# Routing the second mixture tile by tile inside the attention before it

## The diff under test

Routing of the second mixture starts in round 7 of the attention and handles two tiles a round, so that blocks 0 and 1 are routed and block 2 transposed when the attention ends. The normalisation of both the attention's and the router's input moves from VectorE to ScalarE, as scale and offset of one activation, with the offset computed on GpSimd. The addition of the attention's output to x moves from VectorE to GpSimd. GpSimd sends the rows of block 0 in the last two rounds and those of the other blocks as their places are known; padding is sent once the counts are known, ahead of the list of tiles. Block 3 has its logits computed from plain f32 copies in step 1 of the shared expert, and its split halves are made in steps 6 and 7. The diff, cut to its core:

```diff
-PREP_FROM = (7, 6)
+PREP_FROM = 7
+ROUTE_FROM = 7
...
+        def place_at(j):
+
+            first = PAIRS * VW + TPB * 2 * E if j < 2 else 0
+            return bank[1 if j < 2 else 5][:, first:first + TPB * E].rearrange("p (t e) -> p t e", t=TPB)
+
+        def stage_of(j, i):
+
+            return i - TPB * j - ROUTE_FROM
...
-            sp.wait_ge(ids_ready, 1)
+            sp.wait_ge(pads_ready, 1)
...
             sp.wait_ge(slab_split, SHARED_SLABS)
+            sp.wait_ge(ids_ready, 1)
...
-                pool.tensor_tensor(rstd[:, ln, t], var_eps[:, ln, t], minus_half[:, t], ALU.pow).then_inc(rstd_ready[ln], 1)
+                if ln < 2:
+                    pool.tensor_tensor(rstd[:, ln, t], var_eps[:, ln, t], minus_half[:, t], ALU.pow) \
+                        .then_inc(rstd_ready[ln], 1)
+                else:
+                    below = offset[:, ln - 2, t]
+                    pool.tensor_scalar(below, mean_var[:, ln, t, 0], -1.0, None, ALU.mult)
+                    chain(pool.tensor_tensor(rstd[:, ln, t], var_eps[:, ln, t], minus_half[:, t], ALU.pow))
+                    pool.tensor_tensor(below, below, rstd[:, ln, t], ALU.mult).then_inc(rstd_ready[ln], 1)
...
+            def add_attention(t):
+                pool.wait_ge(att_norm, t + 1)
+                pool.tensor_tensor(x[:, t, :], x[:, t, :], onorm[:, t % 2], ALU.add).then_inc(att_added, 1)
+
+            def send_rows(j, first, last):
+                pool.wait_ge(idx_ready, j + 1)
+                for t in range(TPB * j + first, TPB * j + last):
+                    for k in range(TOPK[1]):
+                        pool.indirect_dma_start(
+                            region_d, bass.IndirectOffsetOnAxis(ap=place_idx[:, t, k:k + 1], axis=0),
+                            row_buf[:, t, :], None).then_inc(rows_out[j], 16)
+
             norm_scale(2, 0)
             for t in range(NT):
                 if t % TPB == 1 and t // TPB + 1 < NBLK:
                     norm_scale(2, t // TPB + 1)
-                if t >= PREP_FROM[1] and (t - PREP_FROM[1]) % TPB == 0:
-                    norm_scale(3, (t - PREP_FROM[1]) // TPB)
+                if t >= ROUTE_FROM and (t - ROUTE_FROM) % TPB == 0:
+                    norm_scale(3, (t - ROUTE_FROM) // TPB)
 
                 pool.wait_ge(smax_ready, t + 1)
                 sc = probs[:, t % 2].rearrange("p (h k) -> p h k", h=HEADS)
                 mx = smax[:, t % 2].unsqueeze(2).broadcast_to([P, HEADS, S])
                 pool.tensor_tensor(sc, sc, mx, ALU.subtract).then_inc(shifted, 1)
+                if t >= 2:
+                    add_attention(t - 2)
                 if t in (3, 4):
                     split_slab(t - 3)
+                if t >= NT - 2:
+                    send_rows(0, 2 * (t - NT + 2), 2 * (t - NT + 2) + 2)
+            for t in range(NT - 2, NT):
+                add_attention(t)
             norm_scale(3, NBLK - 1)
             split_slab(2)
-
-            for j in range(NBLK):
-                pool.wait_ge(idx_ready, j + 1)
-                for t in range(TPB * j, TPB * (j + 1)):
-                    for k in range(TOPK[1]):
-                        pool.indirect_dma_start(
-                            region_d, bass.IndirectOffsetOnAxis(ap=place_idx[:, t, k:k + 1], axis=0),
-                            row_buf[:, t, :], None).then_inc(rows_out[j], 16)
+            for j in range(1, NBLK):
+                send_rows(j, 0, TPB)
...
+            def normalise(ln, t):
+                if t % TPB == 0:
+                    act.wait_ge(rstd_ready[ln], t // TPB + 1)
+                if ln == 2:
+                    at_least(act, tr_done[2], t - 1)
+                act.activation(xn_of(ln, t), x[:, t, :], ACT.Identity, bias=offset[:, ln - 2, t:t + 1],
+                               scale=rstd[:, ln, t:t + 1]).then_inc(xn_ready[ln], 1)
+
+            def last_copy(t):
+                act.wait_ge(last_done, t + 1)
+                act.copy(xT_last[:, t], bank[4 + t % 2][:, 0:D].rearrange("p (k n) -> p k n", k=DK)) \
+                    .then_inc(last_evac, 1)
+
+            for t in range(2):
+                normalise(2, t)
             queries(0)
             for i in range(NT + 2):
+                stages = [(j, stage_of(j, i)) for j in range(NBLK - 1)]
                 if i >= 2:
                     j = i - 2
                     act.wait_ge(pT_done, j + 1)
                     at_least(act, pv_done, j - 1)
                     act.copy(probsT[:, j % 2], psum[:, 2:4, :].rearrange("p k n -> p (k n)")).then_inc(pT_evac, 1)
-                if i + 1 < NT:
-                    queries(i + 1)
+                for j, m in stages:
+                    if m in (1, 2):
+                        high(3, TPB * j + 2 * (m - 1))
+                    if m == 4:
+                        router_exp(3, j)
                 if 1 <= i <= NT:
                     act.wait_ge(shifted, i)
                     act.activation(probs[:, (i - 1) % 2], probs[:, (i - 1) % 2], ACT.Exp).then_inc(probs_ready, 1)
-                if PREP_FROM[1] <= i:
-                    prepare(3, 0, i - PREP_FROM[1])
+                if i + 2 < NT:
+                    normalise(2, i + 2)
+                if i + 1 < NT:
+                    queries(i + 1)
+                for j, m in stages:
+                    if m in (0, 1):
+                        for t in range(2 * m, 2 * m + 2):
+                            normalise(3, TPB * j + t)
+                    if m in (1, 2):
+                        high(3, TPB * j + 2 * (m - 1) + 1)
                 if i in (2, 3):
                     slab_high(i - 2)
...
-            act.wait_ge(att_added, NT)
+            act.wait_ge(att_norm, NT)
             slab_high(2)
-            for t in range(TPB, 3 * TPB):
-                high(3, t)
-            for j in (1, 2):
-                router_exp(3, j)
+            router_exp(3, 2)
+            for t in range(NT - TPB, NT):
+                normalise(3, t)
...
             for i in range(NT + 2):
+                stages = [(j, stage_of(j, i)) for j in range(NBLK - 1)]
+                for j, m in stages:
+                    if m == 6:
+                        row_places(j)
+                    if m in (1, 2):
+                        low(3, TPB * j + 2 * (m - 1))
                 if i < NT:
                     if i + TPB + 2 < NT:
                         tile_stats(2, i + TPB + 2)
-                    if i + 2 < NT:
-                        normalise(2, i + 2)
 
                     dve.wait_ge(s_done, i + 1)
                     at_least(dve, pT_done, i - 1)
...
                     dve.wait_ge(pv_done, j + 1)
                     o = bank[1][:, 0:PAIRS * VW].rearrange("p (h w) -> p h w", w=HD + 1)
                     chain(dve.reciprocal(orec[:, j % 2], o[:, :, HD]))
-                    chain(dve.tensor_tensor(onorm[:, j % 2].rearrange("p (h d) -> p h d", d=HD), o[:, :, 0:HD],
-                                            orec[:, j % 2].unsqueeze(2).broadcast_to([P, HEADS, HD]), ALU.mult))
-                    dve.tensor_tensor(x[:, j, :], x[:, j, :], onorm[:, j % 2], ALU.add).then_inc(att_added, 1)
-                if i >= 2:
-                    tile = i - 2
-                    dve.wait_ge(att_added, tile + 1)
-                    tile_stats(3, tile)
-                if PREP_FROM[1] <= i:
-                    prepare(3, 0, i - PREP_FROM[1])
+                    at_least(dve, att_added, j - 1)
+                    dve.tensor_tensor(onorm[:, j % 2].rearrange("p (h d) -> p h d", d=HD), o[:, :, 0:HD],
+                                      orec[:, j % 2].unsqueeze(2).broadcast_to([P, HEADS, HD]),
+                                      ALU.mult).then_inc(att_norm, 1)
+                if i >= 3:
+                    dve.wait_ge(att_added, i - 2)
+                    tile_stats(3, i - 3)
+                for j, m in stages:
+                    if m in (1, 2):
+                        low(3, TPB * j + 2 * (m - 1) + 1)
+                    if m == 3:
+                        router_shift(3, j)
+                    if m == 4:
+                        router_softmax(3, j)
+                        router_groups(3, j)
+                    if m == 5:
+                        router_choose(3, j)
+                        router_norm(3, j)
             dve.wait_ge(att_added, NT)
-
-            for i in range(2 * TPB + 2):
-                if i < 2 * TPB:
-                    normalise(3, TPB + i)
-                if i == 1:
-                    row_places(0)
-                if i >= 2:
-                    low(3, TPB + i - 2)
-                if i == TPB + 2:
-                    router_shift(3, 1)
+            tile_stats(3, NT - 1)
...
-                    router_softmax(3, 1)
-                    router_groups(3, 1)
-                    router_choose(3, 1)
+                    router_softmax(3, 2)
+                    router_groups(3, 2)
                 if k == 1:
-                    router_norm(3, 1)
```

(164 more changed lines are left out.)

78 lines of the change are left out of this document (35 added, 43 removed).

## What the kernel has to compute

```python
x = x + _L1_xattn_ref(_layernorm(x), ctx_2048, ctx_2048)      # scores, softmax, times values
x = x + _L1_ffn_ref(_layernorm(x), gate_w, expert_up_w, ...)

# _L1_ffn_ref
scores = jax.nn.softmax(xt @ gate_w.T, axis=-1)
group_scores = scores.reshape(T, G, E // G).max(axis=-1)
_, gidx = jax.lax.top_k(group_scores, TOPK_GROUP)
...
w, eidx = jax.lax.top_k(masked, K)
w = w / (w.sum(-1, keepdims=True) + 1e-20)
...
for e in range(E):
    out = out + cw[:, e:e + 1] * (_swiglu(xt @ expert_up_w[e].T) @ expert_down_w[e].T)
out = out + _swiglu(xt @ shared_up_w.T) @ shared_down_w.T
```

## Baseline

| | before |
|---|---|
| time, median of 3 runs | 979.25 us (974.65 to 980.62) |
| profiled execution, its own time | 975.8 us |
| its span in the profile | 974.0 us |
| mean granted TensorE clock | 0.943 |
| TensorE busy | 844.3 us (87%) |
| VectorE busy | 580.5 us (60%) |
| ScalarE busy | 359.5 us (37%) |
| GpSimd busy | 459.9 us (47%) |

### One profiled run, no edit

One profiled execution on the slowest core, in us unless ns is written; L12 is line 12 of the kernel. 1 busy time (PEld: TensorE's weight loads), 2 busy tenths in 40 slices (PEclk: granted clock), 3 DMA queues, 4 the chain that ended last, 5 costly groups with the idle time before them and its releaser, 6 DMA issues.

```text
span 974.0 us, 15522 instructions
## 1 busy us (share of the span) xinstructions
PE 844.3 (87%) x4424; PEld 638.8 (66%) x4424; DVE 580.5 (60%) x1339; ACT 359.5 (37%) x721; POOL 459.9 (47%) x476
## 2 busy tenths in 40 slices
PE   5878799999899989999988898788827999999950
PEld 3567686888688867877854465667615777776730
DVE  5489659555855584457468999655713444444438
ACT  3133354455445545544434334223201333332320
POOL 2176446566655465556524442446751334433330
PEclk9999799999999999999998999579968999999985
DMA  9100122332232223323321100382352333333338
GB/s 310 73 1 2 32 81 82 97 98 71 93 91 90 80 82 98 97 85 95 99 71 23 22 20 14 143 365 85 116 188 67 106 102 102 99 103 100 96 101 342
DMA packets 67868, 97.95 MB, mean 101 GB/s; under 512 B 29002, under 2 KB 46542, under 8 KB 67664
## 3 DMA queue, kind: packets, MB, share of 16 engines
q1 hardware_dynamic: 60928, 79.18, 26.3%
q0 software_dynamic: 6864, 17.84, 5.1%
HBM read 74.55 MB, written 24.40 MB: 102 GB/s over the span
## 4 chain that ended last, share of the span: by engine, by line
PE 64%; DVE 23%; issue 4%; DMA 3%; SPq 3%; ACT 3%; POOL 1%; POOLq 0%; DVEq 0%; ACTq 0%
PE psum L1151 11%; PE psum L1152 11%; PE psum L1153 11%; PE psum L1484 9%; PE psum L1503 6%; DVE x L1009 2%; PE psum L1476 2%; PE psum L1493 2%; DVE smax L1001 2%; DVE work L997 2%; DVE h_lo L966 1%; DVE work L953 1%; PE psum L1145 1%; DVE work L956 1%; DVE stats L730 1%
## 5 line engine op out<-in xcount | busy, mean ns | idle before, releaser
L473 POOL TENSOR_TENSOR w_lo<-w_raw,w_hi 128x512 fp32r<-128x512 f32 x88 | 116.0, 1318 | 140.3 <-ACT w_hi L589 140.2
L1151 PE MATMUL psum<-x_hi,w_hi 128*128 128x512 f32 x376 | 152.8, 406 | 0.0
L1153 PE MATMUL psum<-x_hi,w_lo 128*128 128x512 f32 x376 | 150.7, 401 | 0.0
L1152 PE MATMUL psum<-x_lo,w_hi 128*128 128x512 f32 x376 | 150.4, 400 | 0.0
L542 POOL DMA_INDIRECT parts<-w_raw,meta x79 | 77.8, 985 | 139.5 <-ACT w_raw L706 74.0
L953 DVE TENSOR_TENSOR work<-work,weights 128x512 f32<-128x512 f32 x88 | 74.7, 849 | 91.9 <-ACT work L638 91.9
L1484 PE MATMUL psum<-arena,w_raw 128*128 x316 | 108.8, 467 | 1.0 <-issue 0.9
L645 ACT CAST h_hi<-work 128x512 fp32r<-128x512 f32 x88 | 54.6, 621 | 138.5 <-DVE work L956 138.5
L480 POOL TENSOR_TENSOR w_lo<-w_raw,w_hi 128x256 fp32r<-128x256 f32 x88 | 88.5, 1006 | 32.3 <-ACT w_hi L640 32.2
L966 DVE TENSOR_TENSOR h_lo<-work,h_hi 128x512 fp32r<-128x512 f32 x88 | 70.3, 798 | 38.5 <-ACT h_hi L645 36.2
L1153 PEld LDWEIGHTS psum<-x_hi,w_lo 128*128 128x128 f32 x376 | 71.6, 190 | 16.9
(11 more groups left out here) (239 smaller groups left out, 1552.2 us busy)
## 6 DMA issues: line engine op xcount, KB each, us to landing
w_raw<-in_w SPq DMA_DIRECT2D x91, 384.0 KB, 3.1
w_raw<-region SPq DMA_DIRECT2D x79, 128.0 KB, 2.0
arena<-in_wexp SPq DMA_DIRECT2D x16, 608.0 KB, 14.9
arena<-parts SPq DMA_DIRECT2D x16, 512.0 KB, 10.3
region<-xn SPq DMA_DIRECT2D x17, 144.0 KB, 1.8
x<-in_x SPq DMA_DIRECT2D x4, 512.0 KB, 9.3
arena<-in_ctxT SPq DMA_DIRECT2D x4, 512.0 KB, 10.0
arena<-in_ctxV SPq DMA_DIRECT2D x1, 2048.0 KB, 10.2
```

What stands on the lines that cost most here:

```text
L473: pool.tensor_tensor(w_lo[:, q, up], w_raw[:, r, up], w_hi[:, q, up], ALU.subtract) \
L1151: pe.matmul(out, a[0], b[0], start=start, stop=False)
L1152: pe.matmul(out, a[0], b[1], start=False, stop=False)
L1153: return pe.matmul(out, a[1], b[0], start=False, stop=stop)
```

## On the chip

New time over old: 0.975, so faster.

| | before | changed |
|---|---|---|
| median of 4 runs each, us | 976.95 (974.05 to 980.62) | 951.33 (948.69 to 954.80) |
| profiled execution: own time, span, us | 975.8, 974.0 | 948.69, 946.9 |
| mean granted TensorE clock | 0.943 | 0.961 |

The ratio is 0.975, with a 95% interval of 0.972 to 0.979: 25.6 us less. The forecast was 935 us, with a range of 920 to 951 us.

What follows compares the result with a forecast made beforehand. TensorE and VectorE were taken as nearly full in the attention, so the gain was expected behind it: 2 + 11 + 8 + 23.4 = 44.4 us off 979.25 gives 934.8; predicted 935 us, range 920 to 951.

Steps and rivals of the forecast that it cites:

- Step 1: Attention: what VectorE gives up is about what TensorE lacks the room to use, so only 2 us gained.
- its way to the other side: Added products and sends stretch 18 attention rounds by 3 us each, shared stage stays slow: 54 us lost, 34 won, 999 us.
- Step 2: Last onorm to first shared-expert product: 13.4 us of normalising, transposing and splitting blocks 1 and 2 falls to 2.5, 11 gained.
- Step 3: Shared stage: 8 us gained by less routing and a higher clock; then up to the first expert transpose: 23.4 us gained.
- The gap: Shared stage's end to first expert transpose: 27.4 us while rows of blocks 2 and 3 are sent; 4 us kept.
- The side bounds: Whole kernel: chances of 0.95 for faster by over 1%, 0.03 for within 1%, 0.02 for slower.
- Slower: Whole kernel at 999 us, 54 us lost in attention and shared stage as slow as before; chance of slower 0.02.

## Review

### Why the prediction was wrong: the attention grew

**What decided the outcome.** The main cause of the gain is that GpSimd starts its last 48 indirect sends of rows earlier. The experts start once the last row and the padding have landed; in the kernel before TensorE waited 22.1 us for the first tile. Counted from the attention's first score subtraction, these sends start at 128.4 us instead of 150.8 and end at 189.9 instead of 212.6: 22.7 us. Padding issued ahead of the list of tiles adds 5.0 us: the first load follows the last send by 2.95 us instead of 7.91, and the kernel before with only this part took 970.98 against 975.99 us. Together that is the 27.7 us by which the first expert tile is loaded sooner; 3.1 us come back in the expert stage, and 24.6 us are left in the profiles, 25.6 between the medians. That the sends set the end, two kernels show: with one wait added in front of the 48 sends, which held them for 15.0 us, the kernel took 963.4 instead of 951.3 us; with block 0's 16 sends moved behind the attention it took 964.4. The shorter shared stage was needed beside this: it ends at 195.1 instead of 200.8 us, and the experts start at 197.3. Had it kept its 77.0 us instead of 70.3, some 4.5 us of the gain would be lost; that is an estimate from these marks, no run shows it.

**Step 1, the attention: "2 us" gained. This step failed.** The forecast held what VectorE gives up against what TensorE lacks the room for, by busy shares (18.8 and 18.6 us of 20), and let the two nearly cancel. Measured from the first score subtraction to the last onorm (the division that ends a tile's attention), the attention takes 122.6 us instead of 110.4: 12.2 lost, a miss of 14.2 us out of 19.8 in all. Where no routing stands in the rounds there was a gain: six rounds take 34.6 us instead of 38.6. The addition to x, put back on VectorE, leaves them at 34.7 and costs the rest of the attention 5.6 us. What helped the plain rounds may be the normalisation; it wasn't tried alone. Three rounds lost 20.4 us together, and of that shares say nothing: each engine's queue ran in its program's order, and the new work was put in front of work that others wait for.
- Sends of block 0 stand in front of the last subtraction and of the scale that ScalarE waits for. Eight of them take 10.1 us, TensorE stood still for 8.9 us, and the step from tile 13 to 14 takes 14.6 us instead of 5.9. With the sends of block 0 behind the attention it took 7.7 us, and the last onorm came 5.7 us sooner. TensorE's granted clock fell from 0.99 to 0.50 in this pause, but in the kernel before it fell to 0.50 at 610 us too.
- In the round behind block 0's choice of experts TensorE counts places first and so waits 2.0 us for the mask, then 1.6 us for a lower half queued behind the routing; the step takes 12.5 instead of 6.0 us. The round behind block 1's choice is the last of the attention and has the same order: 11.4 instead of 6.3 us, and it stays 11.4 with the sends moved away. Reordering alone, with the same work, took the two steps to 11.0 and 10.9 us (lower halves first) and to 9.6 and 9.8 (scores before the counting, too); the last onorm came 2.1 and 4.3 us sooner, and the second of these kernels took 945.6 instead of 951.3 us. What remains in the two steps, 3.6 and 3.5 us, may be the added work itself or more of its order; that isn't shown.

The forecast did name the sends in front of the last subtractions, as its way to the other side, but with 3 us in each of 18 rounds. It was 6.8 us, in one round, and it was likely, not remote.

**Step 2, from the last onorm to the shared expert: 11 us gained.** It held: 13.4 us became 2.2. Some of that work now stands in the last rounds of the attention, where step 1 had no room for it.

**Step 3, the shared stage and the gap behind it: 8 and 23.4 us gained.** The sum held within 3 us, for partly other reasons. The shared stage, expected to lose 8 us by less routing and a higher clock, lost 6.7 (77.0 to 70.3 us to the end of its last product); it began at a granted clock of 0.50 in both kernels, so the higher clock at its start did not come. From the first shared product (635.04 before, 633.56 changed) to the expert transposes named in the forecast (736.25 and 706.10) 101.2 us became 72.5: 28.7 against 31.4. The gap was put down to sends of blocks 2 and 3; behind 708.84 us only 12 sends of block 3 were left, and 5 us of the gap were padding, 16 transfers that SyncE issued over 18.5 us behind the list of tiles. A send was counted at 0.986 us, its busy time; the next one mostly starts 1.26 to 1.27 us after it, so 48 take 61.5 us and not 47. They still fit, but with no room: they have landed at 700.1 us, the first tile is loaded at 701.6, and the shared expert's last product ends at 703.9.

**Not in the forecast: the expert stage.** From those transposes to the end 237.75 us became 240.8. The same 79 tiles run, and in the kernel whose 48 sends were held back they took 236.4 us; why it takes 3 us more stays open.

**The side bounds.** "Slower" would have taken a shared stage as slow as before and 54 us lost in the attention. The stages that the change emptied did empty; 12 us lost could not outweigh them.

The Trainium skill's GPSIMD Engine Reference, section "Key points", says that GpSimd shares its SBUF interfaces with VectorE, and that VectorE's instructions with two SBUF inputs or in a two-port mode contend with it. The trace before agrees: the addition to x takes 1.60 us while GpSimd subtracts (563.52) and 0.42 us when it doesn't (622.07); a normalisation takes 1.66 us at 511.62, beside a subtraction, and 0.38 us at 527.70. Both long ones end only after the subtraction has ended, 0.28 and 0.15 us behind it.

### What to carry to other kernels

When a serial stretch is pulled forward into a busy stage, the busy shares tell whether there is room, and the order within each queue tells whether the room can be used: for every piece put into an engine's queue, look at what stands behind it and who waits for that. A run of indirect sends is a block on its engine: count it by the distance between starts, and see what it holds up. Then ask which chain sets the next stage's start (here the 48 sends, and the shared expert 3.8 us behind their landing), since what is gained beyond the second chain is lost. The two can pull apart: moved behind the attention, block 0's sends gave it back 5.7 us and cost the kernel 13, as they lengthened the chain that set the end.

### What the runs showed of the hardware

- An indirect send of 128 rows is busy for 0.96 us on GpSimd and the next mostly starts 1.26 to 1.27 us after it, while the expert weights are being transferred (640 to 665 us) as well as after that: 61.5 us for 48. The Trainium skill's page DMA: Bandwidth & Descriptors, section "SWDGE vs HWDGE vs iDMA", says that a core of GpSimd computes the descriptors of such transfers in software; the trace agrees in that the engine is held for each of them.
- Sixteen transfers to addresses read from a register take SyncE 18.5 us to issue, 1.16 us each, and in the kernel before this sat on the critical chain.
- After 8.9 us in which TensorE did nothing its granted clock was 0.50 (1.2 GHz), and it stayed there for some 27 us, to 637, in which TensorE worked with pauses; the same pass over the values took 3.23 instead of 1.85 us. The Trainium skill's TensorE: Matmul & The Clock Gate, Part 1, says that the slow clock is the default and that activity releases it; the trace agrees: the clock was 1.00 again from 638 us, in the first step of the shared expert.
- The clock also fell with no such pause. In the changed kernel it was 0.50 from 586 to 589 us, behind waits of 2.0 and 1.6 us, and a group of scores took 1.98 us instead of 1.08. With VectorE making the lower halves ahead of the routing it was 0.50 from 580 to 586 us, before the wait for the mask; the only wait of TensorE that its trace shows from 562 to 580 us is one of 1.2 us.
